# Expert rows gathered to a ring and added by VectorE; context columns read by TensorE without GpSimd's copy

## What was changed

There are two edits.

**The rows.** `add_first` and `add_second` become `gather_first` and `gather_second`: plain indirect DMAs from `y_sorted` to a ring `y_rows` of four places with two rows of 128 columns each, in the last 1024 columns of `moe2_flat`. Both are issued for tile t+2 in step `t`, at the two places where the additions stood. Two new additions of VectorE, in step n+1, bring the rows to `x`: the first after the row sums (L1319 before), the second after `second_norm`. A gather waits until the additions of tile n-4 are done, and the statistics wait for the count of second additions (`sparse_added`).

**The context.** Pool's copies to `ctx_b` are left in layer 0 alone, whose loop has its addresses in registers. In layers 1 to 3 the value products read their 64 columns of `ctxT` directly, and TensorE's waits for the copies are gone.

```diff
+        y_rows = moe2_flat[:, 3840:4864].rearrange("p (n k d) -> p n k d", n=4, k=2)
...
-            def add_first(l, n):
-                pool.indirect_dma_start(x[:, tile(l, n), :], None, y_sorted, bass.IndirectOffsetOnAxis(ap=pos[l][:, 0, n:n + 1], axis=0),
-                                        compute_op=ALU.add).then_inc(s.first_added[n % 4], 16)
-
-            def add_second(l, n):
-                pool.wait_ge(s.first_added[n % 4], 16 * (SPARSE // 4 * (l - 1) + n // 4 + 1))
-                done(pool, s.second_added[n % 4], 16 * (SPARSE // 4 * (l - 1) + n // 4) - 1)
-                pool.indirect_dma_start(x[:, tile(l, n), :], None, y_sorted, bass.IndirectOffsetOnAxis(ap=pos[l][:, 1, n:n + 1], axis=0),
-                                        compute_op=ALU.add).then_inc(s.second_added[n % 4], 16)
+            def gather_first(l, n):
+                done(pool, s.sparse_added, SPARSE * (l - 1) + n - 4)
+                pool.indirect_dma_start(y_rows[:, n % 4, 0, :], None, y_sorted,
+                                        bass.IndirectOffsetOnAxis(ap=pos[l][:, 0, n:n + 1], axis=0)).then_inc(s.first_rows[n % 4], 16)
+
+            def gather_second(l, n):
+                pool.indirect_dma_start(y_rows[:, n % 4, 1, :], None, y_sorted,
+                                        bass.IndirectOffsetOnAxis(ap=pos[l][:, 1, n:n + 1], axis=0)).then_inc(s.second_rows[n % 4], 16)
...
-                    if r % 2 == 1 and is_batch(b):
+                    if a.l == 0 and r % 2 == 1 and is_batch(b):
...
-                            add_first(a.l - 1, t + 2)
+                            gather_first(a.l - 1, t + 2)
...
-                        if 0 <= t + 1 < SPARSE:
-                            add_second(a.l - 1, t + 1)
+                        if 0 <= t + 2 < SPARSE:
+                            gather_second(a.l - 1, t + 2)
...
-                            dve.wait_ge(s.second_added[r], 16 * (SPARSE // 4 * (a.l - 2) + (t + 4 - RG) // 4 + 1))
+                            dve.wait_ge(s.sparse_added, SPARSE * (a.l - 2) + t + 4 - RG + 1)
...
+                    n = t - 1
+                    if a.l in (2, 3) and 0 <= n < SPARSE:
+                        xt, k = tokens(n + RG), SPARSE * (a.l - 2) + n + 1
+                        landed = 16 * (SPARSE // 4 * (a.l - 2) + n // 4 + 1)
+                        dve.wait_ge(s.first_rows[n % 4], landed)
+                        dve.tensor_tensor(xt, xt, y_rows[:, n % 4, 0, :], ALU.add).then_inc(s.half_added, 1)
                     if a.l:
                         second_norm()
+                    if a.l in (2, 3) and 0 <= n < SPARSE:
+                        dve.wait_ge(s.half_added, k)
+                        dve.wait_ge(s.second_rows[n % 4], landed)
+                        dve.tensor_tensor(xt, xt, y_rows[:, n % 4, 1, :], ALU.add).then_inc(s.sparse_added, 1)
...
-                        pe.wait_ge(s.ctx_b_done, BATCHES + b + 1)
                         done(pe, s.v_evac, a.fill0 + 2 * b - 1)
                         for e in range(2):
-                            ins = mm(S[(r + 1) % 2][64 * e:64 * e + 64, BANK:BANK + 2 * P], ctx_b[0:DC + 1, ((r + 2) // 2) % 2, :], v_blocks[:, e, :])
+                            ins = mm(S[(r + 1) % 2][64 * e:64 * e + 64, BANK:BANK + 2 * P], ctxT[0:DC + 1, b * KEYS:b * KEYS + KEYS], v_blocks[:, e, :])
...
-                                pe.wait_ge(s.ctx_b_done, BATCHES * a.l + b + 1)
+                                if a.l == 0:
+                                    pe.wait_ge(s.ctx_b_done, b + 1)
...
+                                keys = ctx_b[0:DC + 1, par, :] if a.l == 0 else ctxT[0:DC + 1, batch_at(a.l, b) * KEYS:batch_at(a.l, b) * KEYS + KEYS]
+                                ins = mm(GV[64 * e:64 * e + 64, :].rearrange("p (c d) -> p c d", d=D), keys, rhs[:, e, :, :])
```

More of the change, by code:

```diff
@@ L234, in __init__ @@
         self.y_stored = [sem(f"y_stored{n}") for n in range(Y_RING)]
-        self.first_added = [sem(f"first_added{n}") for n in range(4)]
-        self.second_added = [sem(f"second_added{n}") for n in range(4)]
+        self.first_rows = [sem(f"first_rows{n}") for n in range(4)]
+        self.second_rows = [sem(f"second_rows{n}") for n in range(4)]
+        self.half_added = sem("half_added")
+        self.sparse_added = sem("sparse_added")
         self.rowsT_done = sem("rowsT_done")
@@ L1330, in step @@
                         routing(a.l, t, 3)
-                    if is_tile(n):
+                    if is_tile(t + 1):
                         dve.wait_ge(s.sum_done, T + 1)
@@ L2167, in fill @@
                             for e in range(2):
-                                ins = mm(GV[64 * e:64 * e + 64, :].rearrange("p (c d) -> p c d", d=D), ctx_b[0:DC + 1, par, :], rhs[:, e, :, :])
+                                keys = ctx_b[0:DC + 1, par, :] if a.l == 0 else ctxT[0:DC + 1, batch_at(a.l, b) * KEYS:batch_at(a.l, b) * KEYS + KEYS]
+                                ins = mm(GV[64 * e:64 * e + 64, :].rearrange("p (c d) -> p c d", d=D), keys, rhs[:, e, :, :])
                             ins.then_inc(s.v_done, 1)
```

## The computation

```python
x = x + jnp.tanh(g_xattn[0]) * _L0_xattn_ref(_layernorm(x, axis=-1), ctx_768, ...)
x = x + jnp.tanh(g_ffn[0]) * _L0_ffn_ref(_layernorm(x, axis=-1), ...)
x = x + jnp.tanh(g_xattn[1]) * _L1_xattn_ref(_layernorm(x, axis=-1), ctx_768, ...)
x = x + jnp.tanh(g_ffn[1]) * _L1_ffn_ref(_layernorm(x, axis=-1), ...)      # 8 experts, top 2
x = x + jnp.tanh(g_xattn[2]) * _L2_xattn_ref(_layernorm(x, axis=-1), ctx_768, ...)
x = x + jnp.tanh(g_ffn[2]) * _L2_ffn_ref(_layernorm(x, axis=-1), ...)      # 8 experts, top 2, 2 shared
x = x + jnp.tanh(g_xattn[3]) * _L3_xattn_ref(_layernorm(x, axis=-1), ctx_768, ...)
x = x + jnp.tanh(g_ffn[3]) * _L3_ffn_ref(_layernorm(x, axis=-1), ...)      # integers, one scale for all
```

## Baseline

| | |
|---|---|
| median of three runs | 1220.69 us (1220.15 to 1220.71) |
| profiled execution | 1213.56 us |
| its span, first to last instruction | 1211.8 us |
| mean granted clock of PE | 0.935 |
| PE busy | 1092.0 us, 90% |
| DVE busy | 876.1 us, 72% |
| POOL busy | 757.9 us, 63% |
| ACT busy | 577.1 us, 48% |

### Profiler output for the unedited kernel

The page is one execution under the profiler, slowest core; times in us unless marked ns, Lnnn a source line. Parts: engine busy times, 40 slices in busy tenths (PEclk is TensorE's granted clock), DMA queues, the critical chain, the costliest instruction groups (busy, mean ns, idle before and its releaser), DMA issues. The chain is left out here.

```text
span 1211.8 us, 23059 instructions
## 1 busy us (share of the span) xinstructions
PE 1092.0 (90%) x6989; PEld 772.5 (64%) x6990; DVE 876.1 (72%) x2216; ACT 577.1 (48%) x1248; POOL 757.9 (63%) x1010
## 2 busy tenths in 40 slices
PE   7999897889989999998899998999999999999553
PEld 5666563555556678956667766778976666666413
DVE  3899855888798668666678777666767777767496
ACT  2555432555455334444455544224435555554465
POOL 2455522764578864379998887853319988886213
PEclk7999996998898799999999999899999999999865
DMA  7996020000000015601111100023501111100002
GB/s 198 387 402 259 1 80 1 1 2 1 1 17 21 30 48 156 172 12 19 18 21 21 22 23 25 32 62 102 136 3 20 19 21 18 19 12 1 1 0 69
DMA packets 82304, 74.26 MB, mean 61 GB/s; under 512 B 9866, under 2 KB 69683, under 8 KB 82068
## 3 DMA queue, kind: packets, MB, share of 16 engines
q1 hardware_dynamic: 65300, 60.28, 15.6%
q0 software_dynamic: 16896, 12.64, 5.9%
HBM read 27.12 MB, written 45.78 MB: 60 GB/s over the span
## 5 line engine op out<-in xcount | busy, mean ns | idle before, releaser
L768 POOL TENSOR_TENSOR arena<-arena,zinv 128x1024 f32<-128x1024 f32 (+1 forms) x128 | 231.6, 1809 | 69.1 <-DVE zinv L1334 68.3
L1259 DVE TENSOR_REDUCE nmax<-S 128x16 f32<-128x1024 f32 (+1 forms) x128 | 138.9, 1085 | 94.5 <-PE S L1963 90.6
L1963 PEld LDWEIGHTS OX<-arena,pT 128*128 128x128 f32 x1280 | 151.6, 193 | 46.2 <-issue 45.6
L1963 PE MATMUL OX<-arena,pT 128*128 128x128 f32 x1280 | 166.3, 281 | 5.8 <-ACT pT L1043 5.8
L1963 PE MATMUL S<-arena,xT 128*128 128x512 f32 (+1 forms) x320 | 161.4, 603 | 1.1 <-ACT arena L1019 0.8
L1043 ACT ACTIVATE pT<-PT 128x512 f32<-128x512 f32 x224 | 124.5, 596 | 72.0 <-PE PT L2181 71.0
L2181 PE MATMUL PT<-ident,arena 128*128 128x128 f32 x896 | 130.1, 287 | 30.0 <-POOL arena L768 29.2
L2181 PEld LDWEIGHTS PT<-ident,arena 128*128 128x128 f32 x896 | 102.1, 145 | 67.6 <-POOL arena L768 54.4
L1319 DVE TENSOR_REDUCE zsum<-arena 128x16 f32<-128x1024 f32 (+1 forms) x128 | 137.8, 1076 | 0.0
L1310 DVE TENSOR_TENSOR arena<-S,nmax 128x1024 f32<-128x1024 f32 (+1 forms) x128 | 136.1, 1063 | 0.2 <-issue 0.2
L978 ACT ACTIVATE arena<-arena 128x1024 f32<-128x1024 f32 (+1 forms) x128 | 120.7, 943 | 7.1 <-DVE arena L1310 7.0
(11 more groups left out here) (357 smaller groups left out, 2326.7 us busy)
## 6 DMA issues: line engine op xcount, KB each, us to landing
x_sorted<-q_in SPq DMA_DIRECT2D x37, 387.0 KB, 5.3
y_sorted<-q_in SPq DMA_DIRECT2D x37, 384.0 KB, 5.3
arena<-x_sorted SPq DMA_DIRECT2D x62, 129.0 KB, 2.3
y_sorted<-arena SPq DMA_DIRECT2D x62, 128.0 KB, 2.1
x<-in_x SPq DMA_DIRECT2D x4, 512.0 KB, 8.2
out<-x SPq DMA_DIRECT2D x8, 256.0 KB, 2.3
x<-y_sorted,pos POOLq DMA_INDIRECT x96, 3.4
moe_flat<-in_L_gate_up_T SPq DMA_DIRECT2D x1, 1280.0 KB, 6.7
```

Source lines behind the costliest of these rows:

```text
L768: pool.tensor_tensor(pr, pr, z, ALU.mult).then_inc(s.probs_done, 1)
L1259: dve.tensor_reduce(nmax[:, p, 0:H], S[p][:, 0:W].rearrange("p (h k) -> p h k", h=H), AX.X, ALU.max, negate=True).then_inc(s.max_done, 1)
L1963: return pe.matmul(out, lhsT, rhs, start=start, stop=stop)
```

## Timing with the edit

Faster: a run takes 1.3% less time than it did.

Four runs of the changed kernel took 1199.90 to 1209.94 us, median 1203.7, beside 1220.42 us for four of the kernel before: ratio 0.9874, 95% interval 0.9824 to 0.9924. Two further measurements, of six runs each, gave 0.9863 (0.9835 to 0.9890) and 0.9902 (0.9865 to 0.9938). The forecast of 1208.8 us from 1220.69 is a ratio of 0.9903. It lies inside the first and the third interval and just outside the second. The range of 1205.0 to 1215.0 is a ratio of 0.9872 to 0.9953: the first ratio lies just inside it, the third inside, the second just under it, and the median of 1203.7 itself is 1.3 us under the lower end. The mean over all 16 runs of the changed kernel is 1203.4 us, that of the 35 runs of the kernel before beside them 1218.2: 14.8 us, where 11.9 were forecast.

The account below looks back on a forecast made before the run. Late Pool work was taken to hold TensorE up in three stretches, TensorE itself bounding the saturated ones; 8.0 + 0.8 + 3.0 = 11.8 us off the profiled 1213.56, 11.9 off the median 1220.69, gives 1208.8, range 1205.0 to 1215.0.

Parts of the forecast that it names:

- What bounds where: Layers 2 and 3: TensorE bounds two saturated stretches; three others have idle time of 7.97, 0.93 and 2.55 us.
- The gather's price, 1.0: Pool's row DMAs in layers 2 and 3: a plain gather takes 1.0 us instead of 1.652 and 1.584.
- Opening, 8.0: Layer 2, steps 0 to 10: Pool's step falls below TensorE's 6.89 us, saving 8.0 us.
- End of layer 2's rows, 0.8: Layer 2, steps 21 to 23, beside the next layer's scatters: shorter, earlier gathers save 0.8 of 0.93 us.
- Rounding, 3.0: Layer 3, steps 20 to 26, where Pool rounds weights: shorter Pool steps save 3.0 us.
- The copies: Pool's 48 context copies, layers 1 to 3: 0.23 us each, part of the other room; taken as 0 in layer 1.
- rival 1: Pool's gathers cost 1.6 us like the accumulating DMAs; only copies save, 1.7 us, giving 1219.0; chance 0.10.
- rival 4: Layer 1's copies lay on the path, saving up to 3.7 us more, giving 1205.1; chance 0.06.
- The additions at 0.28 and hidden: VectorE, steps 1 to 24: two additions of 0.273 us, 0.55 a step, within the multiply's 1.03 us lead; path cost 0.
- The rule: VectorE's additions: two SBUF inputs contend with Pool, so they are held while it works; result would be 1223.5 us.
- rival 3: Saturated steps: the first addition waits out Pool's 1.0 us gather, losing 14.6 us, giving 1223.5; chance 0.05.
- The second gather one step earlier, in step -2, taken as 0: Pool in step -2: 1.0 us more, against 0.65 and the copy saved there; taken as 0.

Follow-up runs that it names:

- e3: Changed kernel with the accumulating form of the row DMA kept, but adding into the ring; median 1214.19 us, ratio 0.9958 to the kernel before.
- e4: Changed kernel with a third plain gather of the same 128 rows in each step, into an unread spare tile; one run, 1212.82 us.
- e2: Kernel before with only the context edit: no copies in layers 1 to 3, rows still added by accumulating DMAs; median 1212.31 us, ratio 0.9947.
- e1: Changed kernel with Pool's context copies and TensorE's waits kept in layers 1 to 3; median 1208.54 us, ratio 0.9905 to the kernel before.
- e9: Changed kernel with the context copies and TensorE's waits kept in layers 2 and 3 only; median 1201.69 us, ratio 0.9889 to the kernel before.
- e6: Changed kernel with four more 128x128 VectorE additions per step, into a spare tile behind the first addition; one run, 1207.42 us.
- e5: Changed kernel with both VectorE additions moved behind the reciprocal, so that they run during Pool's multiply; one run, 1219.04 us.

## Review

### Why the prediction came out as it did, point by point

- **What bounds where: right.** Of the five stretches the gain came in the three with idle time in the earlier trace rows and in no other. That the prediction's layer 2 steps are numbered one too low changes nothing in it.
- **The gather's price, 1.0: right**, 1.04 and 0.99 us. That the form of the DMA sets the price, e3 shows; that Pool's time for it is what was paid, e4.
- **Opening, 8.0: mis-sized.** It gave 8.93. I multiplied ten steps by the pace of steps 10 to 12, 6.89; the opening steps have less matmul work (435 records in ten steps, against 542 in twelve), and 68.13 / 10 is 6.81.
- **End of layer 2's rows, 0.8: 1.14. Rounding, 3.0: 3.40.** The first was taken off TensorE's idle time alone, the second set between idle time (2.55) and pace (3.4); the new leads, 0.87, 0.38 and 0.56 us in the three overloaded steps, covered all of the rounding. Against the second profile of before the rounding gave 5.64, by the fallen clock, which the sum had no term for.
- **The copies: right in the stretches, open in layer 1.** They give 1.71 us alone (e2), the size that rival 1 worked out, and 0.3 on top of the gathers (e1, e9). On the path of layer 1, where rival 4 put them, they are worth 0.6 us at most. Whether they act there through the clock is open, by the table above.
- **The additions at 0.28 and hidden: right**, with the lead as the reason: e6 uses up what was left of it. That layer 2's lead would keep half a microsecond was right for its tighter steps (0.51 and 0.63). That the additions come off the lead in full was wrong in layer 3, where the shorter gather gave most of it back.
- **The rule and rival 3: the row decided rightly, but the rule is no idle one.** Beside a gather an addition is not held at all, so rival 3's mechanism is not there. Beside the multiply it is held to the end of it (e5), and the reason given in the prediction, that the multiply waits for the reciprocal behind the additions, is what keeps them apart.
- **The second gather one step earlier, in step -2, taken as 0: right at this price.** In e3, at 1.6 us, the third and fourth score maxima of layer 2, just behind it, stand 8.41 us apart instead of 7.33; in the changed kernel it is 7.33 again, and in e4, with one more plain gather in that step, 7.82. That the moved gather makes the difference in e3 is argued from its place, no run has it alone.
- **The end of the span: a term that the sum lacks.** The 1.8 us around the span did not change (1199.90 - 1198.2 = 1.7), but inside it, at its end, Pool's closing DRAIN gave back 1.9 us in each of the nine profiles with about 6100 packets. The terms make 8.93 + 1.14 + 3.40 - 1.9 = 11.6 us against the 11.8 of the sum: near it because the under-sized terms and the missing one cancel, which is luck.
- **Why the runs show more, 14.8 us by the means: about 3 us stay open.** These terms make 11.6. The whole also contains clock changes that fall differently in every run. One of them, in the rounding of layer 3, belongs to the kernel before and added 2.25 us in one of its two profiles; how often it does was not counted. The missing copies of layer 1 may be another part, which is not shown. Scaling the profiled 1213.56 up to a median of three runs, 1220.69, put the forecast at the upper end of where before's runs lie (1210.6 to 1222.2 us, mean 1218.2), and with it the range a little too high.

### What to carry to other kernels

Look for the stretches in which the engine that issues a DMA is the bound, and price the instruction, not the transfer: an accumulating row DMA kept Pool 1.6 us and a plain gather of the same rows 1.0, and the two additions that it leaves to VectorE were free because they fitted into a measured lead. Place additions of two SBUF tensors on VectorE where Pool cannot be at a long tensor operation of its own, for instance ahead of the result that Pool's operation waits for; the same two instructions behind the reciprocal cost 18.6 us. Where runs of one kernel differ by 10 us, compare stretches between fixed points of several profiles, and then set their sum against the means of the runs: what is left over is an effect that the stretches don't have.

### What the hardware showed beyond that

- A VectorE addition of 128x128 with two SBUF inputs that met Pool's 128x1024 multiply took 1.96 us instead of 0.28, ending 0.15 us behind it, while the multiply kept its 1.89. Beside Pool's plain row gather it kept its 0.28 (29 of 96 lay wholly beside one).
- The accumulating row DMA of 128 rows of 128 fp32 is made of many more packets: 96 of them and 96 scatters are 16896 packets, against 6144 with plain gathers for the same 12.64 MB, and lands after 3.4 us where the plain gathers have a median of 2.6.
- Behind the last computing instruction Pool's closing DRAIN held the end of the program: it took 7.9 or 9.8 us, by kernel and not by run. What makes the difference is open.
- A step of layer 3 in which TensorE waited 1.1 to 1.7 us for Pool had its clock fall to 1.2 GHz in three of five profiles; in one of the two of the kernel before it did, and the stretch was 2.25 us longer there.
